# Decoder layer on one core: low halves moved to VectorE, f32 half transposes, and more idle matmuls in the attention and FFN phase

## The chip, the cores and the metric

One core of one Trainium2 chip. The metric is the device time of one execution in microseconds (us); lower is better.

## The reference

A pre-norm decoder layer over x of 64 x 64 tokens with 256 features, in three residual steps (shapes are cut, h is a key head):

```
x = x + gated_delta_attention(layernorm(x))     # 16 key heads, 64 steps; the kernel's first phase
x = x + cross_attention(layernorm(x), ctx, ctx) # 32 query heads of 8, 8 key heads, 64 keys per row
x = x + ffn(layernorm(x))

def cross_attention(q, k, v):
    scores = einsum('bkgsd,bktd->bkgst', qh, kh) / sqrt(8)
    return einsum('bkgst,bktd->bkgsd', softmax(scores), vh)

def ffn(x):                                     # w1 1024 x 256, w2 256 x 1024, each made ternary first
    h = gelu(einsum('bsd,fd->bsf', x, ternary(w1)) + b1)
    return einsum('bsf,df->bsd', h, ternary(w2)) + b2
```

All is float32. The kernel runs the FFN's matmuls in f16 with each operand `v` as two f16 parts, high = f16(v) and low = f16(v - high); the ternary weights are exact in f16.

## The kernel before

The first phase (to 1807 us of the profile) is the recurrent attention with its projections; nothing of it is touched. The second phase does cross attention and FFN. The 4096 tokens make G = 8 groups of 512 rows, four blocks of 128 (p = 0 to 3). The second phase loops over i = 0 to 8, and in each iteration over eight units u = 0 to 7; every engine has its own copy of this loop, and its order written in it is the order of its queue. `live` (i < 8) is the attention of group i, `last` (i > 0) is the FFN of group i - 1 in two halves hf of 256 rows, `following` prepares group i + 1. Semaphores join the engines; `at(n)` is a count of n.

TensorE's work in one unit, by the names in its program: `scores(i, u + 2)`, 16 small f32 matmuls two units ahead into the banks `SCB[h]` (h is the parity of the unit, each with tiles j = 0 and 1); `weighted(i, p)`, 64 matmuls with 18 columns, in u = 2, 4, 6 and for the last block in the next iteration's u = 0; `keep_busy(n)`, n f16 matmuls of zeros with 256 columns, which add zeros to the bank `F2B` and whose result nobody needs; `transposes_of(i, u)`, eight f32 128x128 transposes of the exponentials in the banks `TRB[0]` and `TRB[1]`. The FFN goes between: `hidden` (f1, u = 0 and 4, 64 matmuls in four f), `summed` (f2, u = 2, 3 for half 0 and 6, 7 for half 1), `half_transposed(i - 1, 1)` at the end of u = 2 and `half_transposed(i, 0)` at the end of u = 6, `rows_transposed(i + 1)` in u = 5.

For each score tile, VectorE (`shifted_scores`, L1177 and L1181) takes the maximum and writes the difference to SBUF; ScalarE takes the exponential (`exponentials`, L872), and after TensorE's transposes copies them to SBUF (`transposed`, L879). TensorE's `scores(i, u)` waits until both tiles of the unit two before are subtracted (`sub_done`). `attended` (L1189 to L1197) divides and adds the attention's result, `arrived` (L1133 to L1138) takes the next group's moments, `results` adds the FFN's sum from `F2B`.

The FFN's rows: `moments` on VectorE, `rstd_half` on GpSimd (L674), then `normalized_half` on VectorE (L1162), which also splits the rows into high part (cast, L1167) and low part (subtraction, L1169). `half_transposed` (L1462) transposes both parts in f16, and one ScalarE copy (`ffn_rows`, L866) moves all of it to SBUF. After `hidden`, ScalarE's `gelus` (L888) writes f32; on GpSimd `two_parts` casts the high part (L686) and subtracts the low part (L688), for each of four f of a half. GpSimd also copies the value blocks (L663) and adds the bias.

TensorE's order of a unit before:

```
if u < 6 and live:
    scores(i, u + 2)
if u >= 6 and following:
    scores(i + 1, u - 6)
if u == 0 and last:
    weighted(i - 1, 3)
if u in (2, 4, 6) and live:
    weighted(i, u // 2 - 1)
if fill:
    keep_busy(12 if u in (1, 5) else 6)
if live:
    transposes_of(i, u)
```

`fill` is true for live iterations and u other than 0 and 4.

Of the kernel before, what the change touches and what calls it, by code (L numbers as in the profile page):

```python
# [6 lines left out]
ALU = mybir.AluOpType  # L7
ACT = mybir.ActivationFunctionType
F32 = mybir.dt.float32
F16 = mybir.dt.float16  # L10
# [50 lines left out]
def build(nc, x, ctxT, ctxR, wall, wo, wab, cw, w1, b1, w2, b2, cst, out):  # L61
    ctx = ExitStack()
    with ctx:
# [66 lines left out]
        def scr(lo, n):  # L130
# [60 lines left out]
        SCB, TRB = [BANK[0:2], BANK[2:4]], BANK[4:6]  # L191
        PVB, F2B = BANK[6], BANK[7]
        HT = GT // 2
        TRH = TRB[1][:, :].bitcast(F16).rearrange("p (k t) -> p k t", k=4)


        names = "ld_const ld_w0 ld_w1 ld_w2 ld_w3 ld_tern ld_tern2 w_split w_hi tern_sum tern_all tern_done zeroed conv_scaled idle_zero".split()
# [1 line left out]
        owned = {  # L199
            "sync": """ld_x0 ld_x1 st_xh0 st_xh1 st_eq0 st_eq1 st_be ld_xt0 ld_xt1 ld_xt2 ld_eq0 ld_eq1 ld_pv0 ld_pv1 ld_en0 ld_en1 ld_t0 ld_t1  # L200
                       st_pg0 st_pg1 st_qs0 st_qs1 ld_lp ld_bl ld_ql st_le ld_xa st_x1 ld_y0 ld_y1 ld_y2 ld_kg0 ld_kg1 ld_vt0 ld_vt1 st_out0 st_out1 st_out2""",
            "pool": "rstd lane kg_zero vb_done rstd_a rstd_b hh_done hl_done b2_done",
            "act": """xh_done gate_s dec_exp sq tap0 tap1 tap2 tap3 silu0 silu1 silu2 silu3 vw_ev n_ev qs_ev qt_done xh2 exp_done pt_done gelu_done""",
            "dve": """ln_step xl_done z_done gate_v rhq_done conv0 conv1 conv2 conv3 m_done vl_done pg_done xa_done
                      kn_done ln_a ln_b xhi xl2 mx_done sub_done rs_done ob_done nrm_done x3_done zero_e""",
            "pe": """tr_done gate_mm dec_mm proj0 proj1 proj2 proj3 vw_mm nu_mm qs_mm h_mm out_mm gr_mm
                     tr_a tr_b sc_mm pt_mm pv_mm f1_mm f2_mm""",
        }
# [9 lines left out]
        def at(count):  # L218

            return count + 1  # L220
# [342 lines left out]
        def _(pool):  # L563
# [107 lines left out]
            def rstd_half(i, hf):  # L671
                cols = slice(2 * hf, 2 * hf + 2)
                pool.wait_ge(S["ln_b"], at(7 * (2 * i + hf) + 5))
                nc.gpsimd.tensor_tensor(RSTD[:, 1, cols], VE[:, 1, cols], MHALF[:, 0:2], ALU.pow).then_inc(S["rstd_b"], 1)  # L674
# [3 lines left out]
                xv = XC[i % 3][:, 2 * hf:2 * hf + 2, :]  # L678
                nc.gpsimd.tensor_tensor(xv, xv, B2[:, :][:, None, :].broadcast_to([P, 2, E]), ALU.add).then_inc(S["b2_done"], 1)

            def two_parts(i, hf):
                n = 2 * i + hf
                for f in range(4):
                    pool.wait_ge(S["gelu_done"], at(4 * n + f + 1))
                    pool.wait_ge(S["f2_mm"], at(max(n - 1, 0)))
                    nc.gpsimd.tensor_copy(HH[hf][:, f, :], H[hf][:, f, :]).then_inc(S["hh_done"], 1)  # L686
                    pool.wait_ge(S["hh_done"], at(4 * n + f + 1))
                    nc.gpsimd.tensor_tensor(HL[hf][:, f, :], H[hf][:, f, :], HH[hf][:, f, :], ALU.subtract).then_inc(S["hl_done"], 1)  # L688

            rstd_rows(0)  # L690
            value_blocks(0)
            for i in range(G + 1):
                live, last, following = i < G, i > 0, i + 1 < G
                if last:
                    rstd_half(i - 1, 1)
                    two_parts(i - 1, 0)
                if following:
                    rstd_rows(i + 1)
                if last:
                    biased(i - 1, 1)  # L700
                if live:
                    rstd_half(i, 0)
                if last:
                    two_parts(i - 1, 1)
                if following:
                    value_blocks(i + 1)
                if live:
                    biased(i, 0)


        @block.scalar
        def _(act):
# [149 lines left out]
            def ffn_rows(i, hf):  # L862
                n = 2 * i + hf
                act.wait_ge(S["tr_b"], at(n + 1))
                act.wait_ge(S["f1_mm"], at(4 * max(n - 1, 0)))
                A_.activation(XB[:, hf, :, 0:HT], TRH, ACT.Copy).then_inc(S["xh2"], 1)  # L866

            def exponentials(i, u):
                for j in range(2):
# [39 lines left out]
        def _(dve):  # L909
# [246 lines left out]
            def normalized_half(i, hf):  # L1156
                n = 2 * i + hf
                dve.wait_ge(S["rstd_b"], at(n + 1))
                dve.wait_ge(S["tr_b"], at(max(n - 1, 0)))
                dve.wait_ge(S["xl2"], at(n))  # L1160
                for p in (2 * hf, 2 * hf + 1):
                    V_.tensor_scalar(XN[:, 1, p, :], XC[i % 3][:, p, :], MV[:, 1, p, 0:1], RSTD[:, 1, p:p + 1],  # L1162
                                     ALU.subtract, ALU.mult).then_inc(S["ln_b"], 1)
                hi, lo = XB[:, hf, 0:2, HT:GT], XB[:, hf, 2:4, HT:GT]
                rows = XN[:, 1, 2 * hf:2 * hf + 2, :]
                dve.wait_ge(S["ln_b"], at(7 * n + 7))
                V_.tensor_copy(hi, rows).then_inc(S["xhi"], 1)  # L1167
                dve.wait_ge(S["xhi"], at(n + 1))
                V_.tensor_tensor(lo, rows, hi, ALU.subtract).then_inc(S["xl2"], 1)  # L1169

            def shifted_scores(i, u, j):

# [11 lines left out]
            def attended(i, p):  # L1184
# [11 lines left out]
                dve.wait_ge(S["ln_b"], at(7 * (n // 2)))  # L1196
                V_.bn_stats(STT6[:, 1, p, :], XC[i % 3][:, p, :]).then_inc(S["ln_b"], 1)  # L1197

            def results(i, hf):
                n = 2 * i + hf  # L1200
                dve.wait_ge(S["f2_mm"], at(n + 1))
                xv = XC[i % 3][:, 2 * hf:2 * hf + 2, :]
                dve.wait_ge(S["b2_done"], at(n + 1))
                V_.tensor_tensor(xv, F2B[:, :].rearrange("p (a e) -> p a e", a=2), xv, ALU.add).then_inc(S["x3_done"], 1)
# [3 lines left out]
            for i in range(G + 2):  # L1208
                live, last, following = i < G, 0 < i <= G, i + 1 < G
                for u in range(8):  # L1210
                    if live:
                        shifted_scores(i, u, 0)
                    if u == 2 and last:
                        normalized_half(i - 1, 1)
                    if u == 6 and live:
                        normalized_half(i, 0)
                    if live:
                        shifted_scores(i, u, 1)
                    if u == 0 and i >= 2:
                        results(i - 2, 1)  # L1220
                    if u == 1 and last:
                        attended(i - 1, 3)
                        moments(i - 1, 1)
                    if u in (3, 5, 7) and live:
                        attended(i, u // 2 - 1)
                    if u == 3 and following:
                        arrived(i + 1)
                    if u == 4 and last:
                        results(i - 1, 0)
                    if u == 4 and following:  # L1230
                        normalized(i + 1)
                    if u == 5 and live:
                        moments(i, 0)


        @block.tensor
        def _(pe):
# [217 lines left out]
                    ins.then_inc(S["tr_a"], 1)  # L1455

            def half_transposed(i, hf):
                pe.wait_ge(S["xl2"], at(2 * i + hf + 1))
                for k in range(2):
                    for c in range(2):  # L1460
                        for a in range(2):
                            ins = nc.tensor.transpose(TRH[:, 2 * k + c, P * a:P * a + P], XB[:, hf, 2 * k + a, HT + P * c:HT + P * c + P], IDH[:, :])  # L1462
                ins.then_inc(S["tr_b"], 1)

            def scores(i, u):
# [14 lines left out]
            def transposes_of(i, u):  # L1480
                if u in (1, 5) and i:
                    pe.wait_ge(S["gelu_done"], at(4 * (2 * i - 2 + u // 4) + 4))
                if u == 6 and i + 1 < G:
                    pe.wait_ge(S["qt_done"], at(2 * i + 4))
                for j in range(2):
                    n = 16 * i + 2 * u + j
                    pe.wait_ge(S["exp_done"], at(n + 1))
                    if n >= 2:
                        pe.wait_ge(S["pt_done"], at(n - 1))
                    if j == 1 and u == 3 and i:  # L1490
                        pe.wait_ge(S["xh2"], at(2 * i))
                    if j == 1 and u == 7:
                        pe.wait_ge(S["xh2"], at(2 * i + 1))
                    for q in range(4):
                        ins = nc.tensor.transpose(TRB[j][:, P * q:P * q + P], ES[n % 8][:, P * q:P * q + P], ident)  # L1495
                    ins.then_inc(S["pt_mm"], 1)
# [15 lines left out]

            def hidden(i, hf):
                n = 2 * i + hf
                pe.wait_ge(S["xh2"], at(n + 1))
                for f in range(4):
                    if f >= 2:
                        pe.wait_ge(S["gelu_done"], at(4 * n + f - 1))
# [25 lines left out]
            def keep_busy(n, bank=F2B):  # L1544

                for _ in range(n):
                    mm(bank[:, 0:E], IDH[:, :], idle, start=False, stop=True, skip_group_check=True)  # L1547
# [7 lines left out]
            for i in range(G + 1):  # L1555
                live, last, following = i < G, i > 0, i + 1 < G
                for u in range(8):
                    fill = live and u not in (0, 4)
                    if fill and u in (1, 5) and i:
                        pe.wait_ge(S["x3_done"], at(2 * i - 2 + u // 4))  # L1560
                    if u < 6 and live:
                        scores(i, u + 2)
                    if u >= 6 and following:
                        scores(i + 1, u - 6)
                    if u == 0 and last:
                        weighted(i - 1, 3)
                    if u in (2, 4, 6) and live:
                        weighted(i, u // 2 - 1)
                    if fill:
                        keep_busy(12 if u in (1, 5) else 6)  # L1570
                    if live:
                        transposes_of(i, u)
                    if u in (0, 4) and last:
# [69 lines left out]
```

## Time and profile before

| | |
|---|---|
| median of 3 runs | 2261.75 us (2256.56 to 2263.16) |
| profiled execution: its own time | 2261.75 us |
| profiled execution: span | 2260.0 us |
| mean granted TensorE clock | 0.986 |
| busy share of TensorE, VectorE, ScalarE, GpSimd | 91%, 81%, 68%, 45% |

The span runs from the first to the last instruction; the time of an execution is a little more. The busy share is a mean over two phases with different work, so it does not say what bounds one of them. TensorE's recorded busy time has modelled ends and can hold short stalls. Where "issue" stands in the chain, the engine waited for nothing that the profile shows by name.

### The profile page before, as it was taken

How to read it: one execution, taken by the hardware profiler on the slowest of the kernel's cores; microseconds unless marked ns; L12 is line 12 of the kernel's file. 1: busy time of each engine (PE TensorE's matmuls, PEld its weight loads, DVE VectorE, ACT ScalarE, POOL GpSimd, SP SyncE). 2: the span in 40 equal slices, each digit the busy share in tenths (PEclk: the TensorE clock that was granted, in tenths of full speed). 3: DMA queues.
4: the chain of work that ended last, by engine and by line, in shares of the span. 5: the costliest groups of instructions: out<-in, count | busy, mean ns of one | idle time of the engine just before them, and what ended most of it. 6: DMA issues, size and time to landing. Idle time of an engine off the chain costs nothing.

```text
span 2260.0 us, 60686 instructions
## 1 busy us (share of the span) xinstructions
PE 2066.4 (91%) x23176; PEld 1320.7 (58%) x23176; DVE 1841.9 (81%) x2894; ACT 1538.5 (68%) x2881; POOL 1026.2 (45%) x1376
## 2 busy tenths in 40 slices
PE   2489799999999999999999999999988789999997
PEld 2234366566665666656666565665555467777776
DVE  6788788888888888898988989888866567777774
ACT  3489677777777777777777777777756535666654
POOL 1005765372835538273563827446290113334434
PEclk9999999999999999999999999999999989999999
DMA  8536423243232433323243342333322120111100
GB/s 285 191 119 203 149 77 101 81 102 98 74 99 75 107 82 95 101 71 103 81 100 85 89 104 75 96 88 84 91 67 60 31 61 12 35 53 36 37 21 20
DMA packets 360813, 199.91 MB, mean 88 GB/s; under 512 B 304336, under 2 KB 313296, under 8 KB 358608
## 3 DMA queue, kind: packets, MB, share of 16 engines
q1 hardware_dynamic: 360528, 196.04, 30.8%
q8 instruction: 188, 3.08, 0.6%
q14 instruction: 97, 0.79, 0.1%
HBM read 123.87 MB, written 72.09 MB: 87 GB/s over the span
## 4 chain that ended last, share of the span: by engine, by line
PE 71%; ACT 11%; issue 6%; DVE 4%; POOL 4%; DMA 2%; SPq 1%; ACTq 0%; POOLq 0%; DVEq 0%
PE PS L1297 22%; PE PS L1311 15%; PE PS L1375 6%; PE PS L1390 5%; ACT XN L790 4%; PE PS L1348 3%; ACT Y L767 3%; PE PS L1476 3%; PE PS L1509 3%; PE PS L1547 3%; PE PS L1495 2%; PE PS L1332 2%; PE PS L1537 2%; PE PS L1339 2%; DMA XP<-in_x 1%
## 5 line engine op out<-in xcount | busy, mean ns | idle before, releaser
L1036 DVE SCALAR_TENSOR_TENSOR Y<-PS,CW,Y 128x504 f32<-128x504 f32 (+2 forms) x1536 | 1114.1, 732 | 233.9 <-ACT Y L760 200.0
L1297 PE MATMUL PS<-XT,WH 128*128 128x512 f16 x2048 | 617.3, 383 | 6.3 <-DVE Y L1036 6.3
L760 ACT ACTIVATE Y<-PS,CW 128x512 f32<-128x512 f32 x512 | 394.4, 773 | 324.2 <-PE PS L1297 320.3
L1297 PE MATMUL PS<-XT,WL 128*128 128x512 f16 x1024 | 390.7, 382 | 0.0
L1311 PE MATMUL PS<-WOS,XN 128*128 128x256 f16 x3072 | 380.0, 274 | 2.7 <-DVE XN L1051 1.7
L1311 PEld LDWEIGHTS PS<-WOS,XN 128*128 128x128 f16 x3072 | 301.9, 98 | 95.0 <-issue 3.1
L586 POOL TENSOR_SCALAR KD<-SCR 128x32 f32<-128x32 f32 x16 | 5.8, 362 | 660.9 <-DMA SCR<-PGD 660.9
L611 POOL TENSOR_TENSOR SCR<-SCR 128x31 f32<-128x31 f32 (+15 forms) x496 | 284.9, 574 | 38.9
L1297 PEld LDWEIGHTS PS<-XT,WH 128*128 128x128 f16 x2048 | 168.9, 98 | 209.0 <-issue 42.2
L608 POOL TENSOR_TENSOR SCR<-SCR 128x31 f32<-128x31 f32 (+15 forms) x496 | 271.4, 547 | 38.9
L790 ACT ACTIVATE XN<-PS,KN 128x256 f32<-128x256 f32 x512 | 212.7, 466 | 16.4 <-PE PS L1311 16.4
L766 ACT ACTIVATE XN<-Y 128x512 f16<-128x512 f32 x256 | 160.0, 625 | 76.8 <-PE PS L1311 75.0
L1051 DVE TENSOR_TENSOR XN<-Y,XN 128x512 f16<-128x512 f32 x256 | 192.0, 750 | 10.0 <-ACT Y L767 10.0
L1375 PE MATMUL PS<-XN,M 64*64 64x256 f32 x2048 | 140.1, 387 | 45.5 <-ACT XN L790 45.2
L1297 PEld LDWEIGHTS PS<-XT,WL 128*128 128x128 f16 x1024 | 100.7, 98 | 122.5 <-issue 2.4
L773 ACT ACTIVATE KQ<-Y 128x512 f32<-128x512 f32 x256 | 159.6, 623 | 11.1 <-DVE W L1026 6.4
L767 ACT ACTIVATE Y<-Y 128x512 f32<-128x512 f32 x256 | 157.6, 615 | 0.0
L879 ACT ACTIVATE WH<-PS 128x512 f32<-128x512 f32 x128 | 70.6, 596 | 125.4 <-PE PS L1495 125.4
L1390 PE MATMUL PS<-KQ 128*64 128x128 f32 x2048 | 140.1, 279 | 4.6 <-ACT SCR L804 3.9
L1390 PEld LDWEIGHTS PS<-KQ 128*64 128x64 f32 x2048 | 109.2, 136 | 56.1 <-issue 49.4
L1375 PEld LDWEIGHTS PS<-XN,M 64*64 64x64 f32 x2048 | 77.0, 132 | 107.3 <-issue 98.8
L674 POOL TENSOR_TENSOR RSTD<-VE,MHALF 128x2 f32<-128x2 f32 x16 | 11.3, 707 | 202.5 <-DVE VE L1154 202.5
(140 smaller groups left out, 2976.7 us busy)
## 6 DMA issues: line engine op xcount, KB each, us to landing
PGD<-SCR SPq DMA_DIRECT2D x128, 256.0 KB, 2.1
SCR<-PGD SPq DMA_DIRECT2D x128, 256.0 KB, 3.2
EQD<-XN SPq DMA_DIRECT2D x32, 512.0 KB, 2.6
SCR<-EQD SPq DMA_DIRECT2D x128, 128.0 KB, 2.6
SCR<-QND SPq DMA_DIRECT2D x128, 128.0 KB, 3.1
SCR<-in_wall SPq DMA_DIRECT2D x8, 1024.0 KB, 7.2
SCR<-PGD SPq DMA_DIRECT2D x64, 128.0 KB, 3.2
ED<-SCR SPq DMA_DIRECT2D x16, 512.0 KB, 2.7
```

The costliest lines, as they stand in the source:

```text
L608: nc.gpsimd.tensor_tensor(t, LP[:, j, j + 1:BL][:, :, None].broadcast_to([P, n, m]), LY[:, j, 0:m][:, None, :].broadcast_to([P, n, m]), AL ...
L611: nc.gpsimd.tensor_tensor(LY[:, j + 1:BL, 0:m], LY[:, j + 1:BL, 0:m], t, ALU.subtract).then_inc(S["lane"], 1)
L760: A_.activation(Y[:, b, :], PJ[b][:, :], ACT.Identity, scale=CW[:, h[1] % NH, cw0 + 3:cw0 + 4], bias=CW[:, h[1] % NH, cw0 + 4:cw0 + 5]).th ...
L766: A_.activation(VHL[:, 0, b, :], Y[:, b, :], ACT.Silu)
L767: A_.activation(Y[:, b, :], Y[:, b, :], ACT.Silu).then_inc(S[f"silu{b}"], 1)
L790: ins = A_.activation(VW[:, a, :], VWB[:, E * i:E * i + E], ACT.Copy, scale=KN[:, kn, l:l + 1])
L1036: V_.scalar_tensor_tensor(yv[:, :, m:T], pv[:, :, 0:T - m], CW[:, h[1] % NH, cw0 + 3 - m:cw0 + 4 - m], yv[:, :, m:T], ALU.mult, ALU.add).t ...
L1051: V_.tensor_tensor(VHL[:, 1, b, :], Y[:, b, :], VHL[:, 0, b, :], ALU.subtract).then_inc(S["vl_done"], 1)
L1297: ins = mm(PJ[b][:, :], wt[:, c, w0:w0 + P], XT[:, g % 3, xi, :], start=(n == 0), stop=(n == 5))
L1311: ins = mm(VWB[:, E * i:E * i + E], VHL[:, vk, n, P * a:P * a + P], WOS[:, wk, 2 * (w[1] % NH) + n, :], start=(t == 0), stop=(t == 5))
L1375: ins = mm(AC[a % 2][r:r + 64, E * (a // 2):E * (a // 2) + E], M[b, off % 2, a, :], VW[b, a, :], start=(off % NH == 0 and a < 2), stop=(of ...
L1390: ins = mm(gram[64 * n:64 * n + 64, a], KQ[:, s, 0, c0:c0 + 64], KQ[:, s, :, c0:c0 + 64], start=True, stop=True)
```

## The change

- The low part of the normalised rows is no longer made before the transposes. `half_transposed` transposes the f32 rows, four transposes in place of eight f16 ones; `ffn_rows` copies the f32 result from PSUM to f16 as the high part, and a new function on VectorE, `low_rows`, subtracts it from the same PSUM bank. VectorE calls it in u = 3 and u = 7, between the unit's two score tiles. The cast and the subtraction in `normalized_half` go.
- GpSimd's `two_parts` becomes `high_parts` and only casts; the subtraction of the GELUs' low part goes to VectorE (`low_gelus`), in u = 2 and u = 6 behind both score tiles. `normalized_half` moves there too.
- GpSimd's order changes: `high_parts(i - 1, 0)` ahead of `rstd_half(i - 1, 1)`, and `rstd_half(i, 0)` behind `high_parts(i - 1, 1)` and the value blocks.
- TensorE's order in a unit changes, and the number of idle matmuls.

```diff
             for i in range(G + 1):
                 live, last, following = i < G, i > 0, i + 1 < G
                 if last:
+                    high_parts(i - 1, 0)
                     rstd_half(i - 1, 1)
-                    two_parts(i - 1, 0)
                 if following:
                     rstd_rows(i + 1)
                 if last:
                     biased(i - 1, 1)
-                if live:
-                    rstd_half(i, 0)
-                if last:
-                    two_parts(i - 1, 1)
+                    high_parts(i - 1, 1)
                 if following:
                     value_blocks(i + 1)
                 if live:
+                    rstd_half(i, 0)
                     biased(i, 0)
...
-                A_.activation(XB[:, hf, :, 0:HT], TRH, ACT.Copy).then_inc(S["xh2"], 1)
+                A_.activation(XB[:, hf, 0:2, 0:HT], TRB[1][:, :].rearrange("p (c t) -> p c t", c=2), ACT.Copy).then_inc(S["xh2"], 1)
...
-                hi, lo = XB[:, hf, 0:2, HT:GT], XB[:, hf, 2:4, HT:GT]
-                rows = XN[:, 1, 2 * hf:2 * hf + 2, :]
-                dve.wait_ge(S["ln_b"], at(7 * n + 7))
-                V_.tensor_copy(hi, rows).then_inc(S["xhi"], 1)
-                dve.wait_ge(S["xhi"], at(n + 1))
-                V_.tensor_tensor(lo, rows, hi, ALU.subtract).then_inc(S["xl2"], 1)
...
+            def low_rows(i, hf):
+                n = 2 * i + hf
+                dve.wait_ge(S["xh2"], at(n + 1))
+                dve.wait_ge(S["f1_mm"], at(4 * max(n - 1, 0)))
+                V_.tensor_tensor(XB[:, hf, 2:4, 0:HT], TRB[1][:, :].rearrange("p (c t) -> p c t", c=2), XB[:, hf, 0:2, 0:HT], ALU.subtract).then_inc(S["xl2"], 1)
+
+            def low_gelus(i, hf):
+                n = 2 * i + hf
+                for f in range(4):
+                    dve.wait_ge(S["hh_done"], at(4 * n + f + 1))
+                    V_.tensor_tensor(HL[hf][:, f, :], H[hf][:, f, :], HH[hf][:, f, :], ALU.subtract).then_inc(S["hl_done"], 1)
...
                     if live:
                         shifted_scores(i, u, 0)
-                    if u == 2 and last:
-                        normalized_half(i - 1, 1)
-                    if u == 6 and live:
-                        normalized_half(i, 0)
+                    if u == 3 and last:
+                        low_rows(i - 1, 1)
+                    if u == 7 and live:
+                        low_rows(i, 0)
                     if live:
                         shifted_scores(i, u, 1)
...
+                    if u == 2 and last:
+                        normalized_half(i - 1, 1)
+                        low_gelus(i - 1, 0)
...
+                    if u == 6 and live:
+                        normalized_half(i, 0)
+                    if u == 6 and last:
+                        low_gelus(i - 1, 1)
...
             def half_transposed(i, hf):
-                pe.wait_ge(S["xl2"], at(2 * i + hf + 1))
-                for k in range(2):
-                    for c in range(2):
-                        for a in range(2):
-                            ins = nc.tensor.transpose(TRH[:, 2 * k + c, P * a:P * a + P], XB[:, hf, 2 * k + a, HT + P * c:HT + P * c + P], IDH[:, :])
+                pe.wait_ge(S["ln_b"], at(7 * (2 * i + hf) + 7))
+                for c in range(2):
+                    for a in range(2):
+                        ins = nc.tensor.transpose(TRB[1][:, HT * c + P * a:HT * c + P * a + P], XN[:, 1, 2 * hf + a, P * c:P * c + P], ident)
                 ins.then_inc(S["tr_b"], 1)
...
                     if fill and u in (1, 5) and i:
                         pe.wait_ge(S["x3_done"], at(2 * i - 2 + u // 4))
-                    if u < 6 and live:
-                        scores(i, u + 2)
-                    if u >= 6 and following:
-                        scores(i + 1, u - 6)
+                    if fill:
+                        keep_busy(5)
                     if u == 0 and last:
                         weighted(i - 1, 3)
                     if u in (2, 4, 6) and live:
                         weighted(i, u // 2 - 1)
                     if fill:
-                        keep_busy(12 if u in (1, 5) else 6)
+                        keep_busy(10 if u in (3, 7) else 4)
+                    if u < 6 and live:
+                        scores(i, u + 2)
+                    if u >= 6 and following:
+                        scores(i + 1, u - 6)
+                    if fill:
+                        keep_busy(12 if u in (1, 5) else 4)
                     if live:
                         transposes_of(i, u)
```

The waits of `hidden` and of the transposes behind `half_transposed` change from `xh2` to `xl2`, the low part that is now made last.

## Rows read from the trace of the kernel before

**Rows 1.** Stages: us, PE, PEld, DVE, ACT, POOL busy (count), clock, DMA.

```profile
1844.00:1872.00 28.00, 24.31 (x251) 18.46 (x252) 19.79 (x38) 9.11 (x17) 3.48 (x4) 0.63 0.06 14
...
2168.00:2178.00 10.00, 9.21 (x109) 7.72 (x108) 5.17 (x10) 3.25 (x6) 3.69 (x5) 0.66 0.01 2
...
1931.83:2136.50 204.67, 187.18 (x2592) 148.11 (x2593) 158.33 (x310) 128.26 (x225) 84.77 (x92) 1.00 0.13 37
```

**Rows 2.** The chain that ended last, u = 5 to 7: start, us, what.

```profile
2009.19 1.02 PE PS L1476 x16
2010.21 1.42 PE PS L1547 x12
2011.63 0.48 issue
2012.11 1.15 PE PS L1495 x8
...
2015.02 0.79 issue
...
2016.89 1.98 PE PS L1509 x64
2018.87 0.76 PE PS L1547 x6
2019.63 0.87 PE PS L1495 x8
...
2022.25 0.45 PE PS L1462 x8
2022.70 1.02 PE PS L1476 x16
2023.72 0.76 PE PS L1547 x6
2024.48 1.02 PE PS L1495 x8
2025.51 1.75 PE PS L1537 x16
```

**Rows 3.** Lines from 1983 to 2187 us: busy, mean ns, idle before.

```profile
L1181 DVE TENSOR_TENSOR WL<-PS,MX 128x512 f32<-128x512 f32 x63 | 43.6, 691 | 2.2
L1177 DVE TENSOR_REDUCE MX<-PS 128x8 f32<-128x512 f32 x63 | 43.0, 682 | 0.0
...
L879 ACT ACTIVATE WH<-PS 128x512 f32<-128x512 f32 x62 | 34.1, 596 | 56.4 <-PE PS L1495 56.4
...
L686 POOL CAST WH<-WOS 128x512 f16<-128x512 f32 x32 | 22.8, 711 | 2.5 <-ACT WOS L888 2.5
...
L1162 DVE TENSOR_SCALAR XN<-WOS,MV,RSTD 128x256 f32<-128x256 f32 x16 | 10.4, 689 | 0.0
...
L674 POOL TENSOR_TENSOR RSTD<-VE,MHALF 128x2 f32<-128x2 f32 x7 | 5.0, 708 | 80.2 <-DVE VE L1154 80.2
...
L663 POOL COPY VB<-XT 64x512 f32<-64x512 f32 x4 | 2.6, 647 | 0.1
```

**Rows 4.** Two lines over the whole span: duration min/median/max in ns.

```profile
L1051 DVE TENSOR_TENSOR XN<-Y,XN x256: 677/682/1831, 275.1 to 1797.6; 128x512 f16<-128x512 f32 x128
L1169 DVE TENSOR_TENSOR XB<-XN,XB x16: 977/1524/1636, 1856.1 to 2239.9; 128x512 f16<-128x512 f32 x16
```

**Rows 5.** VectorE in order of time, `attended` to the end of `arrived`.

```profile
1992.02 0.36 DVE L1189 RECIPROCAL U0S<-PS 128x32 f32<-128x32 f32 x1 [1.81 <-PE PS L1509]
...
1995.51 0.17 DVE L1138 TENSOR_SCALAR VE<-MV 128x4 f32<-128x4 f32 x1
```

**Rows 6.** The last half of the FFN in order of time.

```profile
2245.86 3.89 PE L1523 MATMUL PS<-XB,W 128*128 128x256 f16 x32
...
2248.92 1.71 ACT L888 ACTIVATE WOS<-PS,B 128x256 f32<-128x256 f32 x4 [0.27 <-PE PS L1523]
...
2253.89 1.15 POOL L688 TENSOR_TENSOR WH<-WOS,WH 128x512 f16<-128x512 f32 x1
```

More of the change, by code:

```diff
@@ L193, in build @@
         HT = GT // 2
-        TRH = TRB[1][:, :].bitcast(F16).rearrange("p (k t) -> p k t", k=4)
         names = "ld_const ld_w0 ld_w1 ld_w2 ld_w3 ld_tern ld_tern2 w_split w_hi tern_sum tern_all tern_done zeroed conv_scaled idle_zero".split()
@@ L201, in build @@
                        st_pg0 st_pg1 st_qs0 st_qs1 ld_lp ld_bl ld_ql st_le ld_xa st_x1 ld_y0 ld_y1 ld_y2 ld_kg0 ld_kg1 ld_vt0 ld_vt1 st_out0 st_out1 st_out2""",
-            "pool": "rstd lane kg_zero vb_done rstd_a rstd_b hh_done hl_done b2_done",
+            "pool": "rstd lane kg_zero vb_done rstd_a rstd_b hh_done b2_done",
             "act": """xh_done gate_s dec_exp sq tap0 tap1 tap2 tap3 silu0 silu1 silu2 silu3 vw_ev n_ev qs_ev qt_done xh2 exp_done pt_done gelu_done""",
             "dve": """ln_step xl_done z_done gate_v rhq_done conv0 conv1 conv2 conv3 m_done vl_done pg_done xa_done
-                      kn_done ln_a ln_b xhi xl2 mx_done sub_done rs_done ob_done nrm_done x3_done zero_e""",
+                      kn_done ln_a ln_b xl2 mx_done sub_done rs_done ob_done nrm_done hl_done x3_done zero_e""",
             "pe": """tr_done gate_mm dec_mm proj0 proj1 proj2 proj3 vw_mm nu_mm qs_mm h_mm out_mm gr_mm
@@ L679, in biased, with high_parts @@
                 nc.gpsimd.tensor_tensor(xv, xv, B2[:, :][:, None, :].broadcast_to([P, 2, E]), ALU.add).then_inc(S["b2_done"], 1)
-            def two_parts(i, hf):
+            def high_parts(i, hf):
                 n = 2 * i + hf
@@ L686, in two_parts @@
                     nc.gpsimd.tensor_copy(HH[hf][:, f, :], H[hf][:, f, :]).then_inc(S["hh_done"], 1)
-                    pool.wait_ge(S["hh_done"], at(4 * n + f + 1))
-                    nc.gpsimd.tensor_tensor(HL[hf][:, f, :], H[hf][:, f, :], HH[hf][:, f, :], ALU.subtract).then_inc(S["hl_done"], 1)
             rstd_rows(0)
@@ L1159, in normalized_half @@
                 dve.wait_ge(S["tr_b"], at(max(n - 1, 0)))
-                dve.wait_ge(S["xl2"], at(n))
                 for p in (2 * hf, 2 * hf + 1):
@@ L1490, in transposes_of @@
                     if j == 1 and u == 3 and i:
-                        pe.wait_ge(S["xh2"], at(2 * i))
+                        pe.wait_ge(S["xl2"], at(2 * i))
                     if j == 1 and u == 7:
-                        pe.wait_ge(S["xh2"], at(2 * i + 1))
+                        pe.wait_ge(S["xl2"], at(2 * i + 1))
                     for q in range(4):
@@ L1514, in hidden @@
                 n = 2 * i + hf
-                pe.wait_ge(S["xh2"], at(n + 1))
+                pe.wait_ge(S["xl2"], at(n + 1))
                 for f in range(4):
```

## The prediction

> **What bounds the kernel now.** I read the page first, then the chain that ended last for the second phase (from 1807 us), then the busy time by stage, the lines of that phase and the instructions in order of time. The change touches nothing before 1807 us, so everything happens in that phase: eight iterations (i = 0 to 7) of eight units (u = 0 to 7), and a ninth with only the rest of the FFN. Four iterations in the middle take 204.67 us, 51.17 each, with 46.8 us of TensorE in each and the clock at 1.00 (2.4 GHz) [rows 1]; VectorE has 39.6 and GpSimd 21.2. The chain shows the same: nearly all its pieces are TensorE's, in its own order, and the rest are short waits [rows 2]. So TensorE's queue is the bound, and 4.4 us per iteration is all that better hiding could win.
>
> Rows 2 follow u = 5, 6 and 7 of one iteration: scores 1.02, 12 idle matmuls ("fillers") 1.42, a gap of 0.48 until ScalarE's exponentials are there (this engine has just finished the GELUs and loaded a table), transposes 1.15, then 1.76 until 2015.02 with the next iteration's row transposes, a gap of 0.79, then the weighted sums 1.98, six fillers 0.76, transposes 0.87, half transposes 0.45. In u = 7: scores 1.02, six fillers 0.76, transposes 1.02, FFN sums 1.75.
>
> **The price of a filler.** (1.42 - 0.76) / 6 = 0.11 us each, and 0.10 once per group [rows 2]. There are 48 per iteration now (12 in u = 1 and 5, 6 in u = 2, 3, 6, 7, none in 0 and 4). Afterwards there are 21 in u = 1 and 5, 13 in u = 2 and 6, 19 in u = 3 and 7: 106. All 58 more on the path would be 6.4 us per iteration. That alone exceeds the 4.4 us of waits, of which the units shown have 0.48, 0.67 (1.76 less 1.09 for eight transposes) and 0.79, and the mirror unit u = 1 its 0.48; the other 2 us stand in u = 0 and 4, where no fillers are.
>
> **The moved low part is a new wait.** Until now VectorE split the normalised rows into two f16 parts, and eight f16 transposes went out in one ScalarE copy that held up no engine. Now four f32 transposes end the unit u = 2 or 6, ScalarE copies them to f16, and VectorE subtracts that from PSUM (low_rows). VectorE does this in u = 3 or 7 between its first and second shifted score tile. TensorE's next scores (scores(5), or scores(1) of the next iteration) overwrite the bank that this second tile is read from, so they wait. From the end of the half transposes: ScalarE copy 0.60, subtraction from PSUM 0.69, maximum 0.68, subtraction 0.69 [rows 3], with about 0.23 for the handovers (my estimate, five of 0.04 to 0.05): 2.89 us. Fifteen fillers cover 1.75 of it, so 1.14 us is a bare wait. Scores stood directly behind the half transposes before. Hence u = 3 and u = 7 each become 2.89 + scores 1.02 + four fillers 0.54 + transposes 1.02 + sums 1.75 = 7.22, against 1.02 + 0.76 + 1.02 + 1.75 = 4.55: **+2.67 each**.
>
> **The other units.** u = 1: nine fillers 1.09, scores 1.02, twelve 1.42, transposes 0.87 (the exponentials are there by now) = 4.40, against 4.07 with the 0.48 gap: +0.33. u = 2: seven fillers and two groups more, 0.97, and the four f32 transposes take half of 0.87 to 1.15, so 0.05 more than 0.45: +1.02. u = 5: +0.33, and the 0.79 gap goes (five fillers and the weighted sums now stand ahead of those scores): -0.46. u = 6: as u = 2, +1.02. u = 0: no change. u = 4: the scores move behind the weighted sums, 1.98, and find VectorE just ready. After the second tile of u = 3 (2.81 after the half transposes) it has the attended rows and the next moments, 3.66 from 1992.02 to 1995.68 [rows 5], and two tiles, 2 x 1.37: 9.3 us; TensorE arrives at 7.22 + 1.98 = 9.2. Wait 0.1. Sum: 0.33 + 1.02 + 2.67 + 0.1 - 0.46 + 1.02 + 2.67 = **+7.4, a period of 58.6 us**.
>
> **What lies beside other work.** VectorE gives up the cast and the subtraction of the split and gets the eight subtractions of the GELUs' low parts. Their price: 0.68 (the same shapes, L1051, median) to 1.52 (L1169 beside GpSimd work) [rows 4]. Even 1.52 gives 12.2 us more per iteration, under 53 of 58.6. VectorE's order counts more than its sum: in u = 2 and 6 it blocks until GpSimd has cast. From the end of a hidden layer: last GELU 0.9 (2250.63 against 2249.75 in the last one [rows 6]), cast 0.71, copies of the value blocks 1.3 (u = 6 only), the power 0.71, normalising 1.4, four subtractions 2.7 to 6.1, one tile 1.4: 9.1 to 12.5, without the copies 7.8 to 11.2 [rows 3, 4]. The half transposes end 4.40 + 1.76 + 7.85 = 14.0 us after it in u = 6 (7.85 is that unit: 6.83 now and 1.02), and 12.2 in u = 2. So it costs nothing, with 1.0 us to spare at the dear end; without that cover each microsecond shows in full in the chain above. Pages of the Trainium skill bear on this: SBUF — State Buffer, "Who interferes with whom", says that a VectorE instruction with two SBUF inputs contends with a GpSimd one that reads SBUF, and the second fully blocks. The 977 and 1524 ns extremes of L1169 agree. By that page the dear end holds where casts run beside; in the middle neither value alters the sum, in the last iteration they differ by the 1.1 us named there.
>
> **First and last iterations.** i = 0 has no FFN. Units grow by about 6.5 us in sum (u = 3 here by 13 fillers, 1.5). But its clock is 0.63 over 28 us, 10.4 us of full-clock time [rows 1], partly after waits for VectorE that fillers and weighted sums now cover. None back is +6.5, all back -3.9; I take -2. The clock also fell once in i = 6: 10 us at 0.66 [rows 1], about 3, right behind the gaps of u = 5 that now get shorter: -3. i = 7 issues no scores in u = 6 and 7 and no row transposes: +6.1. Ninth iteration: GpSimd paces it, with the last subtraction ending at 2255.04, 9.2 us after the hidden layer's start at 2245.86 [rows 6]. Afterwards the last GELU ends 4.8 after the start (at 2250.63), cast 0.6, subtraction 0.7: 6.1, or 7.2 if casts and subtractions take turns at 1.3 per block. That saves 2.0 to 3.1, and the first half gives back 0.3: -2.5.
>
> **Sum.** i = 1 to 6: 6 x 7.4 = 44.4; clock -3; i = 7 +6.1; i = 0 -2; end -2.5: +43. The profiled execution took 2261.75 us (2260.0 of span), which is also the median. Predicted: **2304 us**, its own range 2290 to 2318.
>
> **Rivals.** (1) The new wait isn't exposed (VectorE's second tile is not what scores wait for, or the copy is quicker): 15 places lose 1.14 us, 17 in all: 2287. Against it: the bank is shared by both, and every duration in the chain has a row. 12%. (2) The clock falls once per iteration, for 3 us as in i = 6, behind the 1.14 us waits: 7 x 3 = 21 more: 2325. For it: the fall in i = 6 followed gaps no larger than these; against it, fillers stand right ahead and six iterations out of eight held 1.00. The Trainium skill (TensorE: Matmul & The Clock Gate, "What's actually happening") says that the throttled state is the default and activity releases it; by that, 58 more fillers keep it released, which is the forecast's side. 7%. (3) VectorE's order is the bound: subtractions at 1.52 and a later rstd run over the 1.0 us of room, by 1 to 3 us per iteration: 2311 to 2325. 7%. (4) Faster: the weighted sums and fillers in front of scores hide nearly all waits, because TensorE's recorded busy time contains stalls and the fillers fill those. It decides if an iteration grows by less than 0.2 us, i.e. if 58 fillers and the 2.89 us chain cost under 5 us together; then -3 (clock) -2 -2.5 = 2254. Against it: 12 and 6 fillers differ by their full 0.66 us in the chain. 3%. No difference: 2%.
>
> **Numbers.** Forecast 69%, the rivals as given. The range reaches to rivals 1 and 2: 2283 to 2326. A measurement of this kernel tells 0.3% (7 us) from no change; slower holds 95%.
>
> **What would show it.** Period near 58.6 with 106 fillers; TensorE idle about 1.1 us ahead of the scores in u = 3 and 7, released by VectorE's shifted tile; no gap ahead of the scores behind the row transposes; clock 1.00 in the middle and higher in i = 0; last subtraction at 6 to 7 us behind the last hidden layer's start. I am wrong if the fillers show below 0.11 us, if low_rows lies beside something, or if the clock falls often.

## The result and the profile after

The changed kernel takes 2301.93 us (median of 4 runs, 2300.52 to 2303.06) against 2261.81 before (2256.56 to 2263.16): ratio 1.0169, 95% interval 1.0148 to 1.0191. The forecast was 2304 us, slower, range 2283 to 2326.

Over all 22 executions of it on record the median is 2298.1 us (2291.65 to 2307.99), so the four above lie on the high side.

The profiled execution took 2296.62 us, span 2294.8, which is 5 us under the median of the four. A likely reason lies ahead of the change: the 130 idle matmuls that open the second phase start at 1799.97 us here and at 1807.50 in the execution before. Over all profiled executions of this study that start lies between 1799.97 and 1808.63, with the same code ahead of it. So the two spans are compared by stage, from that start on.

The stages of the kernel after, as in [rows 1] (us, TensorE, weight loads, VectorE, ScalarE, GpSimd busy with counts, clock, DMA share and GB/s); the first is four middle iterations, the second the start of i = 1:

```profile
1895.53:2126.59 231.06, 210.78 (x2794) 169.84 (x2796) 159.91 (x333) 126.71 (x224) 53.12 (x61) 1.00 0.11 32
1868.00:1876.00 8.00, 7.31 (x37) 5.22 (x36) 3.54 (x9) 5.00 (x9) 1.22 (x2) 0.52 0.15 43
```

231.06 / 4 = 57.77 us per iteration, 6.6 more than 51.17, with the clock at 1.00 again. TensorE is busy 52.7 us of each, so its waits grew from 4.4 to 5.1 us. GpSimd's work fell by 8 us per iteration and that bought nothing.

The chain that ended last, u = 5 to 7 of one iteration, the counterpart of [rows 2] (start, us, what; L1482 is the scores, L1553 the fillers, L1501 the transposes, L1515 the weighted sums, L1543 the FFN's sums, L1468 the half transposes):

```profile
2019.94 0.98 PE PS L1553 x9
2020.93 1.02 PE PS L1482 x16
2021.95 1.42 PE PS L1553 x12
...
2024.98 1.09 PE PS L1461 x8
2026.07 0.55 PE PS L1553 x5
2026.62 1.98 PE PS L1515 x64
2028.59 0.55 PE PS L1553 x4
2029.14 1.02 PE PS L1482 x16
2030.16 0.54 PE PS L1553 x4
2030.70 0.87 PE PS L1501 x8
2031.58 1.75 PE PS L1543 x16
2033.32 0.45 PE PS L1468 x4
2033.80 0.61 ACT XB L861
...
2035.04 0.69 DVE MX L1165
2035.75 0.70 DVE WL L1169
2036.45 0.04 issue
2036.50 1.09 PE PS L1482 x16
2037.59 0.54 PE PS L1553 x4
2038.13 0.87 PE PS L1501 x8
```

Two things are to be seen. The gaps of 0.48 and 0.79 us are gone, filled with fillers and weighted sums. And in u = 7 the chain leaves TensorE: from the end of the half transposes at 2033.77 over ScalarE's copy and VectorE's low part, maximum and difference to the scores at 2036.50, 2.73 us. The 15 fillers run in this time and don't appear in the chain at all. TensorE's own rows in order of time show what the fillers leave open, in square brackets (this is u = 3 of the same iteration; u = 7 looks alike):

```profile
2003.90 1.80 PE L1553 MATMUL PS<-SQ,IDH 128*128 128x256 f16 x15
2006.80 1.09 PE L1482 MATMUL PS<-WL,KQ 32*64 32x256 f32 x16 [1.10 <-DVE WL L1169]
```

Stage by stage, from the weighted sums of u = 0 to those of the next iteration, after less before: opening of the second phase and i = 0, 63.33 against 67.28, -3.95; i = 1, 61.92 against 51.16, +10.76; i = 2 to 6, 288.83 against 258.96, +29.87; i = 7, 53.75 against 47.17, +6.58; the rest, 27.0 against 27.9, -0.93. Sum +42.3; less the 7.5 us of the untouched phase that is the 34.8 us between the spans. The medians differ by 40.1.

### The profile page after: what moved, and what is told of

Same layout as the page of the kernel before. It is cut to its first block, busy times and chain, and to the rows that moved or that the text cites. A ratio compares the mean times of both kernels' runs of the same rounds, so it can differ in the third digit from the quotient of the medians.

```text
span 2294.8 us, 61471 instructions
## 1 busy us (share of the span) xinstructions
PE 2099.4 (91%) x23576; PEld 1356.7 (59%) x23576; DVE 1846.1 (80%) x2942; ACT 1534.8 (67%) x2881; POOL 967.0 (42%) x1312
## 4 chain that ended last, share of the span: by engine, by line
PE 72%; ACT 12%; issue 6%; DVE 5%; POOL 3%; DMA 2%; SPq 1%; ACTq 0%; DVEq 0%; POOLq 0%
PE PS L1304 22%; PE PS L1318 15%; PE PS L1382 6%; PE PS L1397 5%; ACT XN L785 4%; PE PS L1553 4%; PE PS L1355 3%; ACT Y L762 3%; PE PS L1482 3%; PE PS L1515 3%; PE PS L1543 2%; PE PS L1339 2%; PE PS L1501 2%; PE PS L1346 2%; PE PS L1529 1%
## 5 line engine op out<-in xcount | busy, mean ns | idle before, releaser
L685 POOL CAST WH<-WOS 128x512 f16<-128x512 f32 x64 | 40.1, 628 | 231.5 <-ACT WOS L883 229.9
```

## The experiments

All ratios are to the kernel before, run on the same chip; its medians there were 2257 to 2261 us.

**The changed kernel with the old 48 fillers.**

```diff
-                    if fill:
-                        keep_busy(5)
...
-                    if fill:
-                        keep_busy(10 if u in (3, 7) else 4)
...
-                        keep_busy(12 if u in (1, 5) else 4)
+                        keep_busy(12 if u in (1, 5) else 6)
```

> The changed kernel with the old 48 fillers per iteration (12 in u = 1 and 5, 6 in the others, all directly ahead of the transposes); its order and the moved low parts stay. My theory: the moved low part alone costs, since the scores of u = 3 and 7 now stand bare behind the chain of 2.73 us that the trace of the changed kernel shows; the middle iteration is 51.17 + 2 x 2.65 for that, less 0.79 for the gap of u = 5, = 55.7 us, if the clock stays at 1.00: 2289 us. Rival A (the clock falls once per iteration behind the bare wait): 58.7 us per iteration, 2310 us. Rival B (fillers are all of the cost, the chain lies beside them): 51 us per iteration, 2258 us.

Measured: 2305.67 us, ratio 1.0232 (1.0186 to 1.0278). 58 fillers fewer made it no faster; its four executions spread from 2300.74 to 2324.69. Its middle iteration is 57.98 us. Two stretches of it, first the bare wait behind the half transposes of u = 6, then what follows (columns as above):

```profile
2036.00:2040.00 4.00, 1.26 (x19) 0.52 (x17) 2.98 (x6) 1.75 (x3) 0.00 (x0) 0.99 0.00 0
2040.00:2044.00 4.00, 4.00 (x26) 3.45 (x23) 3.10 (x6) 1.38 (x3) 0.00 (x0) 0.58 0.02 6
```

TensorE stands for 2.7 of 4 us, and the clock falls to 0.58 in the next four; six fillers then take 1.40 us and eight transposes 1.71, where 0.76 and 0.87 are usual:

```profile
2040.08 1.40 PE PS L1553 x6
2041.47 1.71 PE PS L1501 x8
2043.18 1.91 PE PS L1543 x16
```

So rival A's fall is real, once per iteration. It costs 1.6 us (0.64, 0.84 and 0.16 in these three rows against 0.76, 0.87 and 1.75), not the 3 us of the rival. The other 0.7 us over my 55.7 is a wait that I had not counted: in u = 2 the weighted sums now stand ahead of the scores and wait 0.66 us for ScalarE's copies (the same wait is shown for the kernel with the order alone, below). 55.68 + 0.66 + 1.64 is the measured 57.98. "Fillers are all of the cost" is refuted. The Trainium skill (TensorE: Matmul & The Clock Gate, "What's actually happening") says that the throttled state is the default and activity releases it; the two stretches agree, but a second wait of the same length in this kernel brought no fall (last section).

**The low part behind the second score tile.** TensorE's order and its 106 fillers as changed:

```diff
-                    if u == 3 and last:
-                        low_rows(i - 1, 1)
-                    if u == 7 and live:
-                        low_rows(i, 0)
                     if live:
                         shifted_scores(i, u, 1)
+                    if u == 3 and last:
+                        low_rows(i - 1, 1)
+                    if u == 7 and live:
+                        low_rows(i, 0)
```

> The changed kernel with one edit: VectorE makes the low part of the rows behind the second score tile of u = 3 and 7, not ahead of it. My theory: the scores there no longer wait for ScalarE's copy and three VectorE instructions, so the bare 1.1 us goes in 15 places, and the middle iteration falls from 57.76 to 55.6 us: 16 us less, 2286 us. Rival (the 15 fillers set the time there and the wait is only recorded beside them): no change, 2302 us.

Measured: 2284.62 us, ratio 1.0120 (1.0097 to 1.0143), 17 us less than the changed kernel. The iteration is 55.38 us (weighted sums at 1934.34 and 1989.72). In its chain the scores follow the fillers without a wait:

```profile
2025.41 1.64 PE PS L1553 x15
2027.04 1.02 PE PS L1482 x16
```

That the tile order is the wait, and its price of 1.1 us in 15 places, is shown: 57.77 less 55.38 is 2.39 us per iteration for its two places. The 17 us are a difference of two medians, and the kernel before had 2261.8 us beside the one and 2257.3 beside the other. The ratios to the kernel before differ by 11 us, and from the 130 idle matmuls on the two traces by 19, so the size per iteration is the firmest.

**Fillers alone; order and fillers alone.** On the kernel before:

```diff
-                        keep_busy(12 if u in (1, 5) else 6)
+                        keep_busy(21 if u in (1, 5) else 13 if u in (2, 6) else 19)
```

> The kernel before with the fillers alone raised to the new counts (21, 13 and 19), in one block at the old place. My theory: 58 at 0.11 us, less the 0.48 us gap in u = 1 and 5, = 5.4 us per iteration (56.6), and the clock's two falls (in group 0 and in i = 6) partly come back: 2262 + 7 x 5.4 - 3 - 2 = 2295 us. Rival (fillers fill stalls that TensorE has anyway, in its recorded busy time): under 2 us per iteration, 2270 us or less.

Measured: 2293.3 us, ratio 1.0164 (1.0149 to 1.0180). Its middle iterations take 55.8 us at a clock of 1.00, or 57.4 us where the clock falls once (0.97 over the iteration); four of the six do. So the fillers by themselves cost 4.6 us per iteration here, not the 5.4 expected, since the transposes behind the longer groups take 0.87 us and not 1.02 to 1.15, and 106 fillers did not keep the clock up.

The second kernel has the changed kernel's lines from `keep_busy(5)` to `keep_busy(12 ...)` and nothing else of it.

> The kernel before with TensorE's new order and its 106 fillers, and none of the moved low parts. My theory: as with the fillers alone, but the 0.79 us gap of u = 5 goes and a filler group or two more come: 56 us per iteration, 2291 us; the difference of 11 us to the changed kernel is then what the moved low part adds beside 15 fillers. Rival (the new order by itself costs, because scores come later for VectorE and ScalarE): over 57 us per iteration, 2300 us.

Measured: 2284.74 us, ratio 1.0123 (1.0106 to 1.0140), an iteration of 55.40 us, clock 1.00. This is the time of the kernel with the late low part, to 0.02 us per iteration: beside 106 fillers the moved low parts cost nothing except through the order of VectorE's tiles. The fillers alone are 36 us, with the new order 27 us; my expectation for the order was 6 us too dear.

**The old fillers and no bare wait.** The late low part with 48 fillers (both edits shown above), and the kernel before with only the weighted sums ahead of the scores:

> The changed kernel with the low part of the rows behind the second score tile and the old 48 fillers per iteration, all ahead of the transposes. My theory: no wait behind the half transposes is left, so neither the 58 fillers nor the chain is paid; the middle iteration is that of the kernel before less the 0.79 gap of u = 5 (the weighted sums stand ahead of those scores): 50.4 us, and the end of the FFN is 1 us shorter: 2250 us against 2257. Rival (without the fillers the clock falls in each iteration, as with 48 fillers and the bare wait): 3 us more each, 2270 us.

> The kernel before with one edit: the weighted sums stand ahead of the scores in each unit; 48 fillers, no low part moved. My theory: only the 0.79 gap of u = 5 goes, 50.4 us per iteration, 2251 us against 2257; the same as with the low parts moved and late, since those lie beside TensorE. Rival (the order of scores and weighted sums costs elsewhere): 51.2 us or more, 2257 us or more.

Measured: 2284.14 us, ratio 1.0098 (1.0080 to 1.0115), where I expected 2250; and 2258.77 us, ratio 0.9987 (0.9972 to 1.0002). The first missed by a wait that the forecast had named and put at 0.1 us: scores(6) of u = 4 behind VectorE. Its chain, from the half transposes of u = 2 to those scores:

```profile
2001.66 0.45 PE PS L1468 x4
...
2003.37 0.36 DVE U0S L1177
...
2005.02 1.40 DVE STT L1128 x4
...
2008.27 0.69 DVE MX L1165
2008.98 0.70 DVE WL L1169
2009.69 0.04 issue
2009.73 1.59 PE PS L1482 x16
```

With 48 fillers TensorE comes to these scores 6.4 us behind the half transposes (1.02 + 0.76 + 0.87 + 1.75 + 1.98) and VectorE frees the bank after 7.6, so it stands for 1.25 us, right ahead of the waits of the hidden layer; the clock is 0.57 in the 8 us that follow 2010, and an iteration takes 54.7 us, or 57.9 with a second fall. In the second kernel the 0.79 gap is gone, but the middle iteration is 51.06 us and not 50.4, since in u = 2 the weighted sums wait for ScalarE's copies, which the scores had covered:

```profile
1884.40 0.60 ACT WH L879
1885.01 0.04 issue
1885.05 2.05 PE PS L1509 x64
```

In the changed kernel five fillers cover nearly all of that. The second kernel's clock also falls in three of its iterations (52.7 to 54.3 us), where the kernel before has one such iteration in its trace.

**The late low part, 48 fillers, moments early.** One edit on the first of these two:

```diff
-                    if u == 3 and following:
+                    if u == 2 and following:
                         arrived(i + 1)
```

(with `arrived` ahead of `normalized_half`).

> The kernel with the late low part and 48 fillers (2284 us), with one more edit: VectorE takes the next group's moments in u = 2, where it waits for GpSimd's casts, not in u = 3 behind the low part. My theory: in that kernel the scores of u = 4 waited for VectorE's chain of copy, low part, attended rows, moments and two tiles; 1.9 us less puts it before TensorE's arrival, the wait goes and with it most falls of the clock: 51.1 us per iteration and about one fall in three, 2262 us. Rival (the clock falls there because of missing fillers and not because of the wait): no change, 2284 us.

Measured: 2260.43 us, ratio 1.0010 (0.9996 to 1.0023), 24 us less by moving 1.9 us of VectorE's work into a wait. Iterations are 50.75 us, or 52.4 to 54.0 where the clock falls. Most of the 24 us is the clock: it was below 0.94 over every middle iteration without this edit, and is 1.00 in three of six with it; the wait itself was 1.25 us per iteration. So the whole of the moved low part can be had for nothing that ten executions can tell, and the 40 us are fillers (27 us in the new order) plus one tile's place (17).

**No fillers in the units.** `keep_busy(0)` on the kernel before.

> The kernel before with no fillers in its units (the 130 ahead of the loop stay). Theory 1: the clock falls to 1.2 GHz in parts of each iteration and costs more than the fillers do; 4 x 0.76 us are saved (in u = 1 and 5 the exponentials are waited for anyway), two falls of 3 us come: 54 us per iteration, 2280 us. Theory 2: the clock holds and fillers are a plain cost: 48.1 us per iteration, 2236 us.

Measured: 2280.45 us, ratio 1.0078 (1.0056 to 1.0099); clock 0.92 over four iterations of 53.6 us. The 48 fillers of the kernel before earn their place.

**The GELUs' low parts on VectorE alone.** The kernel before with `high_parts` on GpSimd and `low_gelus` on VectorE at the end of u = 2 and 6.

> The kernel before with the subtraction of the GELUs' low parts on VectorE and nothing else. My theory: the middle iteration stays at 51.17 us, because neither GpSimd nor VectorE sets the time there; the last iteration, which GpSimd paced, gets 1 to 3 us shorter: 2255 us against 2257. Rival (VectorE, blocked in its order until GpSimd has cast, is late for scores or exponentials): 1 us or more per iteration, 2264 us or more.

Measured: 2258.89 us, ratio 0.9992 (0.9975 to 1.0008). Not to be told from no change; the iterations in its trace stay at 51.16 us, and its end is 0.5 us shorter (27.35 us for 27.89), not 1 to 3.

**Fillers only where TensorE waits.** On the kernel before:

```diff
+                    if fill and u == 6:
+                        keep_busy(6)
                     if u < 6 and live:
                         scores(i, u + 2)
...
-                    if fill:
-                        keep_busy(12 if u in (1, 5) else 6)
+                    if fill and u in (1, 5):
+                        keep_busy(16)
```

> The kernel before, with fillers only where TensorE waits anyway: 16 in u = 1 and 5 (12 before, 0.48 us of gap) and 6 ahead of the scores of u = 6 (0.79 us of gap); none in u = 2, 3 and 7 nor elsewhere in u = 6. My theory: a filler beside a wait is free and one elsewhere costs 0.11 us, so the iteration falls by 4 x 0.76 us to 48.1 us, if the clock holds: 2238 us against 2260. Rival (the fillers of the other units are what holds the clock, as none at all gave falls and 2280 us): one fall of 3 us per iteration, 2260 us or more.

> As the kernel with fillers only in waits, and three more fillers in u = 2, 3, 6 and 7. My theory: 0.43 us each dearer, 1.7 us per iteration, 49.8 us and 2250 us, if the clock holds in both. Rival (the clock needs them): faster than the kernel without the three.

Measured: 2253.44 us, ratio 0.9965 (0.9948 to 0.9981), and with three more (`if fill: keep_busy(16 if u in (1, 5) else 3)`) 2248.02 us, ratio 0.9949 (0.9930 to 0.9968), the fastest kernel of the study. The middle iteration of the first is 49.95 us, not 48.1; the missing fillers turned into a wait for exponentials ahead of the transposes of u = 3 and 7. The first row below is ScalarE's copy of the FFN's rows, which stands ahead of the exponential in ScalarE's queue; the chain lists that time as 0.89 of "issue":

```profile
1996.87 1.02 ACT L866 ACTIVATE XB<-PS 128x1024 f16<-128x1024 f16 x1 [1.54 <-PE PS L1462]
```

```profile
1996.89 0.89 issue
1997.79 0.63 ACT WL L872
1998.41 0.04 issue
1998.46 1.18 PE PS L1495 x8
```

TensorE stands for 0.61 us there, so the six fillers (0.76 us) of u = 3 and of u = 7 were largely beside a wait already, and my rule of 0.11 us each there was wrong. The copy that the prediction says held up no engine does hold up TensorE once the fillers are gone. The first kernel's clock still falls in i = 1 and 2; with three more fillers the iterations are 50.51 us and it stays at 1.00 in all of i = 1 to 7. That the three make it faster than without is likely but not shown: the two ratios' intervals overlap.

> The fastest kernel so far (16 fillers in u = 1 and 5, 6 ahead of the scores of u = 6, three in u = 2, 3, 6 and 7) with the GELUs' low parts subtracted on VectorE. My theory: 0.5 us off the last iteration, as that edit alone gave in its trace, and nothing in the middle: 2247 us, not to be told from 2248. Rival: VectorE now matters, since in this kernel TensorE waits for exponentials in u = 3 and 7; its subtractions stand ahead of the tiles of u = 3 and 7 and cost up to 1 us per iteration: 2255 us.

Measured: 2252.66 us, ratio 0.9968 (0.9955 to 0.9980), iterations of 50.55 us. Neither better nor, by its trace, worse in the middle, apart from one fall of the clock in i = 6 (52.2 us); the rival's 1 us per iteration is refuted. The two kernels ran on different chips and their ranges do not overlap (2248.75 to 2257.00 here, 2245.17 to 2248.29 there). Against the kernel before on their own chips they gain 8.7 and 11.1 us, and the intervals of the two ratios overlap, so no difference is shown.

## Why the prediction was right, and where it missed

The direction, the mechanism and the total held; several terms missed by 1 to 5 us, and their misses nearly cancel. Rival 1 (the wait isn't exposed) is refuted by the late low part, rival 4 (fillers fill stalls that are there anyway) by the fillers alone, rival 2 (a fall in every iteration) by the clock of 1.00 in the middle, rival 3 (VectorE's order) by the room told below. By its own steps:

- **TensorE's queue is the bound, a filler costs 0.11 us.** Held: groups of 4, 5, 9, 12 and 15 take 0.54, 0.55, 0.98, 1.42 and 1.64 us, and the fillers alone made the kernel before 36 us slower (4.6 us per iteration, the rest the clock). The steps for u = 1 with 2 (12.25 us from the hidden layer to the end of the half transposes) came out at 12.25, those for u = 5 with 6 (14.0) at 13.83.
- **The new wait.** Place, members and bare rest (1.10 us against 1.14) held, and the tile order is shown as its cause by experiment. The chain was mis-sized at 2.89 for 2.73, and the transposes behind it take 0.87 and not 1.02: 0.24 us too much in each of u = 3 and 7. With u = 5 and 6 that is most of 58.6 against 57.77, and 5 us of the sum.
- **u = 4, a tie with VectorE.** Held at 0.05 us, but I had it as a small term; it is a cliff. With less cover in front the same work of VectorE cost 24 us (2284 against 2260), by a wait of 1.25 us and the falls of the clock behind it.
- **First iterations.** The clock's return in i = 0 gave -3.95 where I took -2 (my bound for all of it back was -3.9). But it fell at the start of i = 1 instead, 0.52 over 8 us, in an iteration 4.2 us longer than its neighbours. I had no such term; it makes up for the 5 us above. So the total of +43 against +42.3 owes part of its closeness to these two errors, and that is luck. The fall of i = 6 did not return, as forecast. But one trace of each kernel can't show that the change moved these falls. The kernel with only the GELUs' low parts moved has the same code in i = 0 as the kernel before, and its trace has 63.8 us for the opening and i = 0, where the kernel before has 67.3; it has a fall in i = 1 (54.3 us) and none in i = 6, though i = 2 to 5 of the two agree to 0.02 us. So what the clock does in i = 0, 1 and 6 can differ by 3 us with no change in the order of TensorE, and no run here shows that the clock's terms of the sum (-2 and -3) come from the change.
- **Last iterations.** i = 7: +6.6 for +6.1. The end gave -0.93 for -2.5. The second half gained as told, the last subtraction ending 6.7 us after the hidden layer's start (forecast 6.1 to 7.2):

```profile
2282.95 3.89 PE L1529 MATMUL PS<-XB,W 128*128 128x256 f16 x32
...
2287.97 1.67 DVE L1197 TENSOR_TENSOR WH<-WOS,WH 128x512 f16<-128x512 f32 x2 [0.51 <-POOL WH L685]
```

  This answers to [rows 6]. The term that failed is the first half: from one hidden layer's start to the other it took 13.17 us for 11.81, 1.36 more and not 0.3, because the casts now stand ahead of the power and VectorE's four subtractions behind both:

```profile
2275.20 0.71 POOL L673 TENSOR_TENSOR RSTD<-VE,MHALF 128x2 f32<-128x2 f32 x1
...
2277.34 2.64 PE L1543 MATMUL PS<-W,WH 128*128 128x256 f16 x16 [3.66 <-DVE WH L1197]
```

- **VectorE's order has room.** Held, and with more room than told: the subtraction took 0.685 us and not up to 1.52, and in u = 6 the tile behind the four subtractions ends 8.2 us after the hidden layer, where the prediction has 9.1 to 12.5. It read [rows 4] wrongly in one place: 1524 ns is the median of L1169 and not its longest (1636). The subtraction after, then GpSimd's bias addition after and before:

```profile
L1197 DVE TENSOR_TENSOR WH<-WOS,WH x64: 681/685/1067, 1879.2 to 2289.0; 128x512 f16<-128x512 f32 x64
```

```profile
L678 POOL TENSOR_TENSOR WOS<-WOS,B x16: 1268/3460/3471, 1846.6 to 2276.8; 128x512 f32<-128x512 f32 x16
```

```profile
L679 POOL TENSOR_TENSOR WOS<-WOS,B x16: 1264/1272/1437, 1855.8 to 2244.9; 128x512 f32<-128x512 f32 x16
```

  The engine that paid is GpSimd: its bias addition, which starts 0.17 us behind the first of the four subtractions (2024.44 and 2024.28 in one iteration), takes 3.46 us for 1.27, and nobody waits for it. The Trainium skill (SBUF — State Buffer, "Who interferes with whom") says that the second of the two to issue fully blocks: the difference of 2.2 us is about what is left of the four subtractions' 2.5, so the trace agrees; my forecast had put the dear side on the wrong engine. Each of the 16 executions of L1169 in the kernel before, 977 to 1636 ns, began while a GpSimd instruction was running, so there VectorE was the second.

## What to carry to other kernels

Ask of every idle matmul whether it stands beside a wait: 50 per iteration, 38 of them in its waits, beat 48 that took no account of them by 11 us, the 106 of the change's kind on the same kernel by 45, and none at all by 32 (medians; the kernel before differs by up to 2.6 us between the chips that these ran on). When an engine's instruction is put between two tiles, follow who overwrites what the second tile reads; one change of the order of VectorE's instructions was worth 2.4 us in every iteration. And a tie in the forecast is a cliff: move work into a known wait (24 us here) before trusting it.

## What was unexpected of the hardware

The clock is paid behind a wait and not in it: after the 2.7 us that the kernel with the old 48 fillers stands ahead of u = 7, six fillers took 1.40 us for 0.76. So removing 58 fillers of 0.11 us and leaving that wait bare changed the iteration by only 0.2 us (57.77 to 57.98). But a wait of that length does not always bring the clock down. The same kernel has a second one, ahead of u = 3, and there it held (its stretches, TensorE alone):

```profile
2008.00:2012.00 4.00, 1.71 (x23) 1.00 0.11 24
2012.00:2016.00 4.00, 4.00 (x70) 1.00 0.16 37
```

What tells the two apart (the further gaps of u = 5 stand ahead of the one that fell) was not tried. Nor does the number of fillers decide it. The changed kernel, with its 1.1 us waits behind 15 fillers, and the other kernels with 106 fillers held 1.00 in i = 2 to 6, except the one that has all of them at the old place and the 0.79 us gap left (0.97 in three of these). But the kernel with 50 fillers, 38 of them in its waits, held 1.00 in i = 1 to 7 too. Why is open.
